# A recommender kernel whose prologue is re-planned: six PSUM banks for the high parts, the first-layer weights loaded ahead of the last table pieces, and lookups and splits in another order

**Profiler page.** One profiled execution on the slowest core, in us unless ns is written; L12 is line 12 of the kernel. 1 busy time (PEld: TensorE's weight loads), 2 busy tenths in 40 slices (PEclk: granted clock), 3 DMA queues, 4 the chain that ended last, 5 costly groups with the idle time before them and its releaser, 6 DMA issues.

```text
span 466.9 us, 13894 instructions
## 1 busy us (share of the span) xinstructions
PE 431.1 (92%) x5606; PEld 369.4 (79%) x5606; DVE 375.1 (80%) x635; ACT 243.0 (52%) x541; POOL 342.9 (73%) x363
## 2 busy tenths in 40 slices
PE   0659966999999999999999999999999999999997
PEld 0228855889898888989888798888979888898976
DVE  6995986598986898798977799877987979878732
ACT  1874845427283653718365272745627184562823
POOL 5775787777777777777777777777777777777772
PEclk9758987999999999999999999999999999999999
DMA  6796531111112111111101111121111111011110
GB/s 198 250 267 194 145 74 14 17 38 14 27 15 40 15 18 20 14 36 14 25 13 18 32 13 26 13 36 15 13 24 15 36 13 26 13 13 15 14 16 7
DMA packets 24343, 21.04 MB, mean 45 GB/s; under 512 B 8784, under 2 KB 23168, under 8 KB 24192
## 3 DMA queue, kind: packets, MB, share of 16 engines
q1 hardware_dynamic: 12608, 14.60, 10.5%
q0 software_dynamic: 11488, 6.09, 9.9%
q10 hardware_dynamic: 224, 0.03, 0.0%
HBM read 20.67 MB, written 0.02 MB: 44 GB/s over the span
## 4 chain that ended last, share of the span: by engine, by line
POOL 68%; issue 23%; PE 7%; DMA 1%; DVE 0%; ACT 0%; POOLq 0%; ACTq 0%; DVEq 0%
POOL rows L399 68%; PE pw L803 1%; PE pt L834 1%; PE pf L783 1%; PE pf L784 1%; PE pt L760 1%; DMA rows<-in_table,fslot 0%; PE pt L842 0%; DMA fbase<-in_field_base 0%; PE pf L874 0%; ACT xt L973 0%; PE pw L748 0%; DVE scaled L602 0%; PE pt L825 0%; PE pf L796 0%
## 5 line engine op out<-in xcount | busy, mean ns | idle before, releaser
L399 POOL DMA_INDIRECT rows<-in_table,fslot x359 | 342.7, 955 | 115.0 <-issue 111.7
L783 PE MATMUL pf<-own_high,q_hot 128*128 128x462 f32 x399 | 158.5, 397 | 2.3 <-DVE q_hot L564 2.3
L784 PE MATMUL pf<-own_rest,q_hot 128*128 128x462 f32 x399 | 149.7, 375 | 0.0
L928 ACT ACTIVATE weight<-pw 128x784 f32<-128x784 f32 x128 | 106.4, 866 | 35.5 <-PE pw L748 34.4
L834 PEld LDWEIGHTS pt<-xt,w_sb 128*128 128x128 f32 x840 | 97.8, 193 | 1.3
L834 PE MATMUL pt<-xt,w_sb 128*128 128x128 f32 x840 | 98.3, 277 | 0.0
L783 PEld LDWEIGHTS pf<-own_high,q_hot 128*128 128x128 f32 x399 | 75.9, 190 | 16.4 <-issue 5.4
L784 PEld LDWEIGHTS pf<-own_rest,q_hot 128*128 128x128 f32 x399 | 76.2, 191 | 7.7
L520 DVE TENSOR_TENSOR lo_hot<-lo,beside 128x2048 bf16<-128x2048 bf16 x64 | 77.6, 1212 | 0.0
L574 DVE SCALAR_TENSOR_TENSOR picked<-cand_of,ocand,pf 128x462 f32<-128x462 f32 x57 | 39.4, 691 | 36.1 <-PE pf L784 36.0
L936 ACT ACTIVATE title_sums<-pt 128x128 f32<-128x128 f32 x16 | 4.4, 276 | 109.6 <-PE pt L760 109.6
(11 more groups left out here) (125 smaller groups left out, 316.2 us busy)
## 6 DMA issues: line engine op xcount, KB each, us to landing
rows<-in_table,fslot POOLq DMA_INDIRECT x359, 2.4
piece<-in_own_table SPq DMA_DIRECT2D x10, 231.0 KB, 3.7
q_row<-q_rows SPq DMA_DIRECT2D x15, 128.0 KB
xt<-in_own_table SPq DMA_DIRECT2D x7, 231.0 KB, 3.9
w_sb<-in_w SPq DMA_DIRECT2D x1, 1536.0 KB
h<-in_own_table SPq DMA_DIRECT2D x6, 231.0 KB
weight<-in_video_t SPq DMA_DIRECT2D x1, 1024.0 KB
scaled<-in_own_table SPq DMA_DIRECT2D x4, 231.0 KB, 4.7
```

The costliest lines, as they stand in the source:

```text
L399: pool.indirect_dma_start(out=rows[s][:, f, :], out_offset=None, in_=table, in_offset=bass.IndirectOffsetOnAxis(ap=fslot[s][:, f:f + 1], a ...
L783: nc.tensor.matmul(pcand, hot[:, j, :], own_high[k][:, j, :], start=(j == 0), stop=False)
L784: last = nc.tensor.matmul(pcand, hot[:, j, :], own_rest[k][:, j, :], start=False, stop=(j == JS - 1))
L928: nc.scalar.activation(weight[:, :, first_item:first_item + n * GI].rearrange("p h (n i) -> p i h n", i=GI), pw[:, 2 * half:2 * half + 2, ...
```

**Timings so far.**

| what | value |
|---|---|
| median of 3 runs | 467.01 us (466.84 to 467.41) |
| profiled execution, own time and span | 468.68 us, 466.9 us |
| busy TensorE, VectorE, ScalarE, GpSimd | 431.1, 375.1, 243.0, 342.9 us |
| indirect gathers on GpSimd | 359, mean 955 ns |
| GpSimd's idle time before a gather with no releaser shown | 111.7 us, 358 times, longest 3.0 us |
| HBM and SBUF traffic, 20 to 30, 30 to 40, 40 to 50 us | 206, 307, 83 GB/s |
| TensorE busy of 150 us, from 150 to 300 us | 148.86 us |

**Computes.**

```python
# B=2048 rows, F=26 fields, V=12500 entries, E=32, L=20 title words, VT=6250
emb   = second_tables[f_idx, Xi] * Xv[:, :, None]            # (B, 26, 32)
first = sum(first_tables[f_idx, Xi] * Xv, axis=1)
fm    = 0.5 * (sum(emb, 1)**2 - sum(emb * emb, 1))
title = sum(title_table[title_feature] * title_value[:, :, None], axis=1)
video = video_feature @ video_W.T + video_b
deep  = concat([emb.reshape(B, F * E), title, video], axis=1)  # (B, 896)
x     = relu(relu(deep @ W1 + b1) @ W2 + b2)                   # 512, then 256 wide
out   = first + sum(fm, axis=1) + sum(x, axis=1) + bias
```

**Change tried.** The high parts of the first 14 pieces go into six PSUM banks instead of two. The load of W1 is placed ahead of pieces 8 to 13, the read of the second tile's one-hot rows moves to ScalarE's queue, and the title products of tile 0 are done in four stages between the high parts. TensorE does the candidates of tile 1 for both own fields, and its first two title products, before tile 0's transposes. VectorE splits the first 14 pieces in two runs, looks up one field of tile 1 before tile 0's fields and the other after, and splits the last 14 pieces in pairs between other work, where they were split in runs of 5, 5 and 4. The number of gathers and of splits is as before.

```diff
--- before.py
+++ after.py
@@ -68,7 +68,7 @@
 PIECES = [(k, j) for k in range(OWN) for j in range(JS)]
 
 
-EARLY = JS * FROM.count(1)
+EARLY = 2 * JS
 EARLY_SLOTS, LATE_SLOTS = 8, 5
 SLOT_OF = [n % EARLY_SLOTS if n < EARLY else (n - EARLY) % LATE_SLOTS for n in range(len(PIECES))]
 USES = [SLOT_OF[:n + 1].count(SLOT_OF[n]) for n in range(len(PIECES))]
@@ -78,6 +78,7 @@
 
 WORDS = 2 * GROUPS
 TITLE_STAGES = [range(0, HI // 2), range(HI // 2, HI)]
+FIRST_STAGES = [range(n * HI // 4, (n + 1) * HI // 4) for n in range(4)]
 
 
 def looked_up_ahead(t):
@@ -219,7 +220,11 @@
         pf = ps("pf", [P, BANK])
         pcand = pf[:, 0:CW]
 
-        high_p = [pt[0][:].rearrange("p k n -> p (k n)")[:, 0:CW], pf[:, 0:CW]]
+        spare = [pt[0][:].rearrange("p k n -> p (k n)")[:, 0:CW], pf[:, 0:CW]]
+        spare += [pw[:, b, 0:CW] for b in range(BANKS)]
+
+        HIGH_IN = [0, 1, 0, 1] + [(0, 2, 3, 4, 5)[n % 5] for n in range(EARLY - 4)]
+        high_p = [spare[b] for b in HIGH_IN]
 
 
         beside = ps("beside", [P, BANK])
@@ -346,14 +351,10 @@
             sp.dma_start(q_minus[:], q_constants[1, :, :]).then_inc(own_constants_loaded, 16)
             sp.dma_start(cand_of[:], candidate_row).then_inc(own_constants_loaded, 16)
             sp.dma_start(fvalue[:], field_value).then_inc(values_loaded, 16)
-            for n in range(EARLY_SLOTS, EARLY_SLOTS + 2):
-                load_piece(n)
-            sp.wait_ge(q_written, 16)
-            load_q(1, 1)
-            for n in range(EARLY_SLOTS + 2, EARLY):
-                load_piece(n)
             sp.dma_start(w1_sb[:, 0:KB - 1, :],
                          w1[0:(KB - 1) * P, :].rearrange("(k p) n -> p k n", p=P)).then_inc(weights_loaded, 16)
+            for n in range(EARLY_SLOTS, EARLY):
+                load_piece(n)
             sp.dma_start(w1_sb[0:FREST, KB - 1, :], w1[(KB - 1) * P:F * E, :]).then_inc(weights_loaded, 16)
             sp.dma_start(w1_sb[TITLE, KB - 1, :], w1[F * E:(F + 1) * E, :]).then_inc(weights_loaded, 16)
             sp.dma_start(w1_sb[VIDEO, KB - 1, :], w1[(F + 1) * E:(F + 2) * E, :]).then_inc(weights_loaded, 16)
@@ -373,6 +374,7 @@
                 sp.wait_ge(q_hot_ready[k], turn(t - 2, k))
                 load_q(t, s)
 
+            sp.wait_ge(q_written, 16)
             load_q(2, 0)
             reload_words(1)
             for n in range(EARLY, len(PIECES)):
@@ -528,12 +530,16 @@
                 k, j = PIECES[n]
                 if n < EARLY:
                     dve.wait_ge(high_moved, n + 1)
-                    high = high_p[n % 2]
+                    high = high_p[n]
                 else:
                     dve.wait_ge(high_ready, n + 1)
                     high = own_high[k][:, j, :]
                 nc.vector.tensor_tensor(own_rest[k][:, j, :], piece[SLOT_OF[n]], high,
                                         ALU.subtract).then_inc(rest_ready, 1)
+
+            def split(a, b):
+                for n in range(a, b):
+                    subtract_high(n)
 
             def own_rows():
 
@@ -648,63 +654,66 @@
             other_slots()
             own_rows()
             prepare(1, 1)
-            one_hots(0, 0, [2])
-            for n in range(0, 2):
-                subtract_high(n)
-            one_hots(0, 0, [3])
-            for n in range(2, 6):
-                subtract_high(n)
+            one_hots(0, 0, [2, 3])
+            split(0, 2)
             one_hots(0, 1, [0])
-            for n in range(6, 10):
-                subtract_high(n)
+            split(2, JS)
             dve.wait_ge(own_constants_loaded, 48)
             nc.vector.tensor_copy(q_of_p, q_of[:]).then_inc(constants_moved, 1)
             dve.wait_ge(constants_moved, 1)
             dve.wait_ge(q_loaded[1], 16)
             own_one_hots(1, 1, 0)
+            split(JS, EARLY)
             one_hots(0, 1, [1])
-            for n in range(10, EARLY):
-                subtract_high(n)
+            look_up(1, 1, 0)
             dve.wait_ge(values_loaded, 16)
             nc.vector.tensor_copy(fvalue_p, fvalue[:, 0, :]).then_inc(value_moved, 1)
 
             def tile(u, s):
                 t = 2 * u + s
-                splitting = isinstance(t, int) and t == 0
-
-                def split(a, b):
-                    if splitting:
-                        for n in range(EARLY + a, EARLY + b):
-                            subtract_high(n)
-
                 fields(u, s, prepared=True)
                 one_hots(u + s, 1 - s, [2])
                 look_up(t + 1, 1 - s, 0)
-                split(0, LATE_SLOTS)
-                if not splitting:
-                    own_one_hots(t + 1, 1 - s, 2)
+                own_one_hots(t + 1, 1 - s, 2)
                 if s == 0:
                     words(u + 1)
                 one_hots(u + s, 1 - s, [3])
-                split(LATE_SLOTS, 2 * LATE_SLOTS)
                 if s == 0:
                     spread_words(u + 1)
                 look_up(t + 1, 1 - s, 1)
-                if not splitting:
-                    own_one_hots(t + 1, 1 - s, 3)
+                own_one_hots(t + 1, 1 - s, 3)
                 second_bias(t, ph2, h2_summed, t + 1)
                 one_hots(u + 1, s, [0])
-                split(2 * LATE_SLOTS, 2 * JS)
-                if not splitting:
-                    look_up(t + 1, 1 - s, 2)
+                look_up(t + 1, 1 - s, 2)
                 dve.wait_ge(q_loaded[s], 16 * (u + 1 + s))
                 own_one_hots(t + 2, s, 0)
                 one_hots(u + 1, s, [1])
-                if not splitting:
-                    look_up(t + 1, 1 - s, 3)
-
-            for s in range(2):
-                tile(0, s)
+                look_up(t + 1, 1 - s, 3)
+
+            def first_tile():
+
+                fields(0, 0, prepared=True)
+                split(EARLY, EARLY + 2)
+                one_hots(0, 1, [2])
+                split(EARLY + 2, EARLY + 4)
+                look_up(1, 1, 1)
+                words(1)
+                split(EARLY + 4, EARLY + 6)
+                one_hots(0, 1, [3])
+                split(EARLY + 6, EARLY + 8)
+                spread_words(1)
+                split(EARLY + 8, EARLY + 10)
+                second_bias(0, ph2, h2_summed, 1)
+                one_hots(1, 0, [0])
+                split(EARLY + 10, EARLY + 12)
+                dve.wait_ge(q_loaded[0], 16)
+                own_one_hots(2, 0, 0)
+                split(EARLY + 12, EARLY + 13)
+                one_hots(1, 0, [1])
+                split(EARLY + 13, EARLY + 14)
+
+            first_tile()
+            tile(0, 1)
             with dve.Fori(1, PAIRS - 1) as u:
                 for s in range(2):
                     tile(u, s)
@@ -775,8 +784,7 @@
                 if js[0] == 0:
                     pe.wait_ge(q_hot_ready[k], turn(t, k))
                     if isinstance(t, int) and t == FROM[k]:
-
-                        pe.wait_ge(rest_ready, max(EARLY, (k + 1) * JS))
+                        pe.wait_ge(rest_ready, (k + 1) * JS)
 
                     pe.wait_ge(picked_ready, looked_up_ahead(t) + k + 1)
                 for j in js:
@@ -810,13 +818,15 @@
 
                 before_last = isinstance(t, int) and t == TILES - 2
                 own = own_of(t + 1)[0:OWN - 1] if before_last else own_of(t + 1)
-                products(t + 1, 0)
-                fold_title(t)
-                candidates(t + 1, 0, A_STAGES[0])
-                products(t + 1, 1)
-
-                if isinstance(t, int) and t == 0:
+                ahead = isinstance(t, int) and t == 0
+                if ahead:
                     pe.wait_ge(weights_loaded, WEIGHTS)
+                else:
+                    products(t + 1, 0)
+                    fold_title(t)
+                    candidates(t + 1, 0, A_STAGES[0])
+                    products(t + 1, 1)
+
                 pe.wait_ge(scaled_ready, t + 1)
                 pe.wait_ge(title_ready, t + 1)
                 pe.wait_ge(h2_biased, t + 1)
@@ -825,7 +835,8 @@
                     last = nc.tensor.transpose(pt[k // FPB][0:n, k % FPB, :], scaled[s][:, P * k:P * k + n], ident[:])
                     if k in (FPB - 1, KB - 1):
                         last.then_inc(transposed, 1)
-                candidates(t + 1, 0, A_STAGES[1])
+                if not ahead:
+                    candidates(t + 1, 0, A_STAGES[1])
 
                 for m in range(KH):
                     for k in range(KB):
@@ -835,7 +846,8 @@
                                                 start=(k == 0), stop=(k == KB - 1))
                 last.then_inc(h1_summed, 1)
                 products(t + 1, 2)
-                candidates(t + 1, 1, range(JS))
+                if not ahead:
+                    candidates(t + 1, 1, range(JS))
                 products(t + 1, 3)
                 pe.wait_ge(h1_ready, t + 1)
                 for k in range(KH):
@@ -886,25 +898,33 @@
 
                 k, j = PIECES[n]
                 pe.wait_ge(high_ready, n + 1)
-                if n > 1:
-
```

(57 more changed lines are left out.)

**Outcome.** The kernel now needs 10.1% more time.

The changed kernel takes 514.62 us (median of 4 runs, 512.97 to 515.89), the kernel before 467.16 us (median of 4, 466.84 to 467.41): a ratio of 1.1014, 95% interval 1.0973 to 1.1056. It is slower by 47.5 us. The profiled execution took 513.40 us with a span of 511.6 us.

A forecast was written before the change was run, and what follows sets the result against it. The prediction took GpSimd's stream of gathers to bound the kernel: 467.0 us, less 1.3 for shorter holds and 0.7 for the gap at W1's load, gives 465.0 us, range 462.6 to 467.6 us.

The forecast's parts named there:

- GpSimd's stream of gathers sets the end: Whole kernel: GpSimd holds 68% of the last-ending chain and its issue gaps 23%; a gather costs 1.24 us with its gap.
- TensorE, at 148.86 us busy of 150, can follow: TensorE keeps pace with the earlier gathers, as it too waits briefly for scaled rows; no time was added.
- The strongest other way: Prologue: loads pile up, gap grows to 4 us, seven split pairs hold gathers 4.9 us; 469.7 us; slower given 0.13.
- the gap before the 29th gather: Prologue: 2.96 us gap, 2.66 us too much; moving W1's load removes or shifts it, about even, worth 0.7 us.
- A gain of 2.0 us from calmer gathers in the prologue: Prologue gathers: 1.3 us from shorter holds by splits plus 0.7 us from the gap at W1's load.
- the shorter holds: Prologue gathers under VectorE's splits: pairing the late splits cuts hold from 3.2 to 1.9 us, a gain of 1.3 us.
- more PSUM banks, earlier lookups and earlier title products: Prologue: what TensorE gains by these ends in a wait for gathered rows, worth nothing; 359 gathers stay 359.

**Why the prediction was wrong, and what in it held.**

The main cause of the 47.5 us is one move that the change makes outside the prologue. It stands in the diff, in ScalarE's tile function, but not in the description of the change. ScalarE builds the one-hot matrices for the second own field (3.1 us per tile; an own field is one that TensorE looks up by products with such matrices) at the head of every tile from tile 1 on, ahead of its copies of the title products out of PSUM. TensorE needs the banks that those copies free and stops twice, for 1.39 and 0.79 us in one tile; its granted clock falls to 0.50 in the second stop and stays there for about 3 us. A tile takes about 31 us instead of 27.5 us. With that move alone made to the kernel before it took 516.87 us; with that move alone undone in the changed kernel it took 464.93 us. Of the difference of 49.7 us between 514.62 and 464.93 us, 21.2 us went when TensorE was kept busy through the stops, and 28.5 us stayed. The re-planned prologue gave back 2.6 us.

The steps of the prediction, one by one:

- "GpSimd's stream of gathers sets the end". This held for the kernel before and for the changed kernel with the matrices put back (chain of waits: GpSimd 68%, its gaps 23% in both). It failed for the changed kernel, where TensorE has 71% of the chain and the gathers wait 16.1 us for slot numbers.
- "TensorE, at 148.86 us busy of 150, can follow". This is the step that failed. The prediction read the change as one of the prologue and never priced the hunk in ScalarE's tile function, though that code runs for 14 of the 16 tiles. What it put at nothing measured 49.7 us. The number that it quoted was itself the warning: 1.1 us idle in 150 us is no room for a delay of 3.1 us in each tile. The timeline of the kernel before could have bounded it. In one tile the first title product and the second, which needs the banks that ScalarE frees, are

```profile
182.05 0.58 PE L748 MATMUL pw<-hi_part,lo_hot 60*128 60x49 bf16 x32
...
184.77 0.58 PE L748 MATMUL pw<-hi_part,lo_hot 60*128 60x49 bf16 x32
```

  The second starts 2.7 us after the first, and that leaves no room for 3.1 us of other work before the first copy.
- The strongest other way was named as loads piling up in the prologue and every pair of splits holding a gather, with 469.7 us. That did not come: the gap before the 29th gather shrank from 2.96 us to 1.61 us, and the gathers of the late splits were held for less time. The slower outcome came from a place that the prediction had not looked at.
- A gain of 2.0 us from calmer gathers in the prologue. This held once the matrices were put back: 467.50 - 464.93 = 2.57 us. In the changed kernel the gap gave 1.35 us where 0.7 us was forecast. Gather 66 started 3.0 us earlier in all, which leaves about 1.7 us for the shorter holds where 1.3 us was forecast. The gathers between 40 and 73 us bear that out: over their usual 0.94 us they take 1.5 us in all, against 3.3 us in the kernel before. How much of it is the pairing of splits stays open. With the prologue of before and only the matrices ahead, thus with the same splits, the same sum was 2.1 us, as five gathers were held 0.4 us each and none for 2.0 us. The holds depend on how splits and gathers happen to fall.
- That more PSUM banks, earlier lookups and earlier title products are worth nothing by themselves. The traces agree as far as they go: in the kernel with the matrices put back VectorE still waits 27.9 us in 15 waits for gathered rows. No run took these parts alone.

Gathers and splits do collide as the prediction said. In the kernel before, one gather took 2.97 us; it started 0.15 us after the beginning of a run of four splits that read both operands from SBUF. Three others started 0.11 us after the beginning of one such split, which takes 0.6 us, and took 0.4 us more than usual, about what was left of that split. The Trainium skill, SBUF — State Buffer, section “SBUF: two separate sides”, states that a VectorE instruction with two SBUF inputs and a GpSimd instruction that reads SBUF exclude each other on a shared port for the length of the instruction; by that rule holds of the rest of a split are expected, and the trace agrees with it for these three. Why one gather was held through all four splits of its run is not shown.

**What to carry to other kernels.**

Sort the hunks of a change by how often their code runs before pricing any: here a move in a loop body that runs 14 times cost 49.7 us, and the whole re-planned prologue gave 2.6 us. An engine that is half idle (ScalarE at 52%) can still be first in line for another at one point of the tile. Ahead of the PSUM copies that free banks, 3.1 us of work cost 3.5 us per tile, 2.0 us of stop and 1.5 us of lower clock; behind the copies the same work ran beside TensorE's first layer and cost nothing that shows. And where two engines are level to within 1%, a step that is off the chain of waits is not free: its room is the idle time of the nearer engine, not the distance to the chain.

**What the runs showed of the hardware.**

The granted clock of TensorE fell in stops that are short. Between 192.8 us and 195.4 us TensorE stood for 1.39 and 0.79 us with a small piece of work between; the clock was 0.98 from 194 to 195 us, 0.50 from 195 to 198 us and back at 1.00 by 199 us, after TensorE had been busy all through 196 to 199 us. In the kernel before, whose listed stops between 150 and 300 us are 0.29 to 0.44 us, it was 1.00 over that stretch; with the stops of the changed kernel it was 0.93. Filling the stops with products that nobody reads brought it back to 1.00 and gave 21.2 us, so over 40% of a loss that looked like waiting was clock. The Trainium skill, TensorE: Matmul & The Clock Gate, Part 1 (The HAM clock gate), describes the clock as throttled by default and released by activity, with an idle state at half rate and a busy state at full rate; the levels of 0.50 and 1.00 agree with that.
